# Cross attention: sums of the queries' squares as rows per head, turned by two transposes

### What does this kernel compute?

```python
def rmsnorm(x, g, eps=EPS):
    var = jnp.mean(jnp.square(x), axis=-1, keepdims=True)
    return x * jax.lax.rsqrt(var + eps) * g
...
q = (hidden_states @ Wq).reshape(B, Sq, H, D)
k = (encoder_hidden_states @ Wk).reshape(B, Skv, H, D)
v = (encoder_hidden_states @ Wv).reshape(B, Skv, H, D)
q = rmsnorm(q, gq)
k = rmsnorm(k, gk)
scores = jnp.einsum('bqhd,bkhd->bhqk', q, k) * scale
attn = jax.nn.softmax(scores, axis=-1)
out = jnp.einsum('bhqk,bkhd->bqhd', attn, v)
return out.reshape(B, Sq, H * D) @ Wo
```

### Which lines change?

The sums of a batch become 16 products that accumulate into one 16 x 256 block: the weight of head h is a 128 x 16 tile with ones in column h and zeros elsewhere, and the squares of that head (128 x 256) move. VectorE copies the block to SBUF, two transposes turn it into the 128 x 32 layout of before in another bank, and the means are read from there. The sums go to the start of step 11, ahead of the scores of that step, and the transposes to the end of it, where the sums were; VectorE's copy stands at the start of its step 11. Two buffers and the zeros and ones are set up once.

```diff
-        out += [("sums", b, 0)] if s == 11 else []
+        out += [("sums", b, 0), ("means", b, 0)] if s == 11 else []
...
         if kind == "sums":
+            return sums_sb(b + 1)
+        if kind == "means":
             return mean(b + 1)
...
+        pick, rows = sb("pick", [P, H, H]), sb("rows", [H, S])
...
                 elif kind == "sums":
                     pe.wait_ge(*q_sq(8 * b + 8))
                     pe.wait_ge(*bank_free(kind, b, i))
+                    if b == 0:
+                        pe.wait_ge(*picked(1))
                     for h in range(H):
-                        for qt in range(2):
-                            last = pe.matmul(out[:, qt * H + h:qt * H + h + 1], sq[:, h, qt * P:(qt + 1) * P], k.ones[:, 0:1], start=True, stop=True)
+                        last = pe.matmul(out[0:H, 0:S], pick[:, h, :], sq[:, h, :], start=h == 0, stop=h == H - 1)
                     last.then_inc(*sums.tick())
+                elif kind == "means":
+                    pe.wait_ge(*sums_sb(b + 1))
+                    pe.wait_ge(*bank_free(kind, b, i))
+                    for qt in range(2):
+                        last = pe.transpose(out[:, qt * H:(qt + 1) * H], rows[:, qt * P:(qt + 1) * P], k.ident[0:H, 0:H])
+                    last.then_inc(*rows_ps.tick())
...
                 m = H * (it - 1) + s
+                if it < NB and s == 11:
+                    piece("sums", it, 0)
                 if 0 <= m < N:
                     score(m)
...
                     for u in pieces(it, s):
-                        piece(*u)
+                        if u[0] != "sums":
+                            piece(*u)
...
+            def take_sums(b):
+                dve.wait_ge(*sums(b + 1))
+                if b:
+                    dve.wait_ge(*rows_ps(b))
+                dve.tensor_copy(rows[:, :], bank("sums", b, 0)[0:H, 0:S]).then_inc(*sums_sb.tick())
...
-                dve.wait_ge(*sums(b + 1))
-                dve.tensor_scalar(rq, bank("sums", b, 0)[:, 0:2 * H], 1.0 / hd, EPS, ALU.mult, ALU.add).then_inc(*mean.tick())
+                dve.wait_ge(*rows_ps(b + 1))
+                dve.tensor_scalar(rq, bank("means", b, 0)[:, 0:2 * H], 1.0 / hd, EPS, ALU.mult, ALU.add).then_inc(*mean.tick())
...
+            dve.memset(pick[:, :, :], 0.0).then_inc(*vc.tick())
+            dve.wait_ge(*vc.now())
+            dve.memset(pick[:, :, :].rearrange("p a b -> p (a b)")[:, 0:H * H:H + 1], 1.0).then_inc(*picked.tick())
...
                 m = H * (it - 1) + s
+                if it < NB and s == 11:
+                    take_sums(it)
                 if 0 <= m < N:
                     largest(m)
```

More of the change, by code:

```diff
@@ L2588, in l2_cross @@
     squared, k_sum, sums, mean, root, scaled = k.sig("squared"), k.sig("k_sum"), k.sig("sum_ps"), k.sig("mean_square"), k.sig("root"), k.sig("head_scaled")
+    sums_sb, rows_ps, picked = k.sig("sum_taken"), k.sig("max_turned"), k.sig("cleared")
     kt_ps, kt_sb, vo_ps, vo_sb = k.sig("stack_turned"), k.sig("stack_dve"), k.sig("vo_ps"), k.sig("vo_taken")
@@ L2782, in at_act @@
                             take_queries(b, i)
-                        elif kind == "sums":
+                        elif kind == "means":
                             take_root(b)
@@ L2869, in at_dve @@
                     for kind, b, i in todo:
-                        if kind == "sums":
+                        if kind == "means":
                             means(b)
```

### What did one profiled run look like?

One profiled execution on the slowest core, in us unless ns is written; L12 is line 12 of the kernel. 1 busy time (PEld: TensorE's weight loads), 2 busy tenths in 40 slices (PEclk: granted clock), 3 DMA queues, 4 the chain that ended last, 5 costly groups with the idle time before them and its releaser, 6 DMA issues. The chain is left out here.

```text
span 2791.5 us, 35700 instructions
## 1 busy us (share of the span) xinstructions
PE 2100.1 (75%) x12825; PEld 1478.7 (53%) x12872; DVE 1581.8 (57%) x3073; ACT 1107.5 (40%) x2234; POOL 1007.5 (36%) x1048
## 2 busy tenths in 40 slices
PE   6676735999974888856525688878999968797755
PEld 2333313776754777743303344546888845554444
DVE  6877674444444555545687655544546555455466
ACT  3255415555432444422264144542444434312534
POOL 2766501666536656651152033321233212100012
PEclk8756767999987999988757878978999989799787
DMA  3222100000004444420100000011000000010000
GB/s 134 72 57 56 39 21 28 18 12 22 9 1 155 159 159 155 155 71 15 45 0 37 2 3 3 3 54 46 1 1 1 1 1 2 2 39 7 2 37 15
DMA packets 48431, 114.59 MB, mean 41 GB/s; under 512 B 5472, under 2 KB 18144, under 8 KB 46976
## 3 DMA queue, kind: packets, MB, share of 16 engines
q1 hardware_dynamic: 46720, 108.10, 12.0%
q0 software_dynamic: 1536, 4.20, 0.5%
HBM read 100.09 MB, written 11.14 MB: 40 GB/s over the span
## 5 line engine op out<-in xcount | busy, mean ns | idle before, releaser
L1717 POOL TENSOR_SCALAR l0f_probs<-l0f_probs,l0f_tot 128x128 f32<-128x128 f32 (+1 forms) x256 | 190.8, 766 | 134.1 <-DVE l0f_tot L1671 133.9
L1939 PE MATMUL ps<-l0f_xh,l0f_wh 128*128 128x256 f32 x480 | 147.9, 308 | 49.6 <-DVE l1x_dBu L594 28.3
L1200 DVE TENSOR_REDUCE l2a_a_max<-ps 128x6 f32<-128x768 f32 x128 | 119.4, 954 | 87.6 <-PE ps L1052 87.0
L2889 POOL TENSOR_TENSOR l2x_probs<-l2x_probs,l2x_rc 128x512 f32<-128x512 f32 x64 | 66.6, 1041 | 265.1 <-DVE l2x_rc L2804 265.1
L1256 POOL TENSOR_SCALAR_AFFINE_SELECT l2a_a_probs<-l2a_a_probs 128x256 f32<-128x256 f32 (+1 forms) x192 | 88.5, 485 | 172.8 <-ACT l2a_a_probs L1162 150.9
L2054 POOL TENSOR_TENSOR l0f_wl<-l0f_raw,l0f_wh 128x1024 fp32r<-128x1024 f32 x60 | 141.8, 2376 | 17.3 <-ACT l0f_wh L1979 17.2
L1941 PE MATMUL ps<-l0f_xh,l0f_wl 128*128 128x256 f32 x480 | 139.8, 291 | 0.0
L1601 ACT ACTIVATE l0f_probs<-ps,l0f_neg 128x128 f32<-128x128 f32 (+1 forms) x256 | 104.6, 426 | 88.3 <-DVE l0f_neg L1661 88.3
L1940 PE MATMUL ps<-l0f_xl,l0f_wh 128*128 128x256 f32 x480 | 139.5, 291 | 0.0
L619 POOL TENSOR_TENSOR l1x_y<-l1x_y,l1x_hc 128x512 f32<-128x512 f32 x64 | 80.8, 1284 | 126.4 <-DVE l1x_hc L610 126.4
L1939 PEld LDWEIGHTS ps<-l0f_xh,l0f_wh 128*128 128x128 f32 x480 | 95.4, 199 | 57.4 <-issue 31.8
(11 more groups left out here) (758 smaller groups left out, 5919.6 us busy)
## 6 DMA issues: line engine op xcount, KB each, us to landing
l0f_raw<-in_e_l0f SPq DMA_DIRECT2D x60, 512.0 KB, 3.8
l0x_bc<-scratch_bc SPq DMA_DIRECT2D x32, 512.0 KB, 4.8
l0f_raw_d<-in_e_l0f SPq DMA_DIRECT2D x60, 256.0 KB, 3.7
scratch_rows<-zero SPq DMA_DIRECT2D x1, 3840.0 KB, 19.0
l0f_xb<-scratch_rows SPq DMA_DIRECT2D x15, 256.0 KB, 4.1
scratch_results<-l0f_yb SPq DMA_DIRECT2D x15, 256.0 KB, 4.4
l0f_slab<-in_g_l0f SPq DMA_DIRECT2D x8, 448.0 KB, 3.5
l1f_raw<-in_w_l1f SPq DMA_DIRECT2D x1, 3072.0 KB, 10.2
```

The lines of the kernel that those rows point to most:

```text
L1200: dve.tensor_reduce(M[:, 2 * half:2 * half + 2, j, :], src.rearrange("p a (c n) -> p a c n", c=NB_), AX.X, ALU.max).then_inc(*unit_max.tick())
L1717: last = pool.tensor_scalar(pr[:, u % 3, a, r], pr[:, u % 3, a, r], tot[:, u % 3, qt, a:a + 1], None, ALU.mult)
L1939: pe.matmul(out, hi, xh[:, j % 2, c, :], start=c == 0, stop=False)
```

### How fast was the old version?

| | |
|---|---|
| time, median of 3 runs | 2777.11 us (2775.63 to 2784.5) |
| the profiled execution: time, span | 2792.75 us, 2791.5 us |
| TensorE matmul, weight load | 2100.1 us (75%), 1478.7 us (53%) |
| VectorE, ScalarE, GpSimd | 1581.8 us (57%), 1107.5 us (40%), 1007.5 us (36%) |
| mean granted TensorE clock | 0.839 |
| scores of one head at a clock of 1.00 (2 products of 256 columns) | 1.03 us |
| wait of VectorE for the sums, all 4 batches | 57.5 us |

### What was expected?

Bound: TensorE, its sums heading an unoverlapped chain in batch 0 and holding the loop up in batches 1 to 3. Batch 0's gain, the later batches' small net saving and the clock: about 5 us from 2777, so 2772 us, range 2764 to 2784.

### What happened to the run time?

The edit hardly moved the run time (-0.23%).

The changed kernel took 2774.34 us (median of 16 runs, 2772.69 to 2777.7), the kernel before 2780.58 us over 16 runs beside it (2775.63 to 2787.81). The ratio is 0.9977 with a 95% interval of 0.9969 to 0.9984: faster, by 6.2 us.

A forecast was written before the change was run, and what follows sets the result against it.

The forecast's parts named there:

- the mechanism: Sums of all batches: 32 loads with one-column products give way to 16 streaming products that should keep the upper clock level.
- The sizes of the products: New sums: 16 products of 256 columns take 7.0 to at most 7.9 us; copy, transposes and hand-overs about 1.0 us.
- Batch 0's path to the means: First batch, nothing overlapping: sums, copy and transposes together end sooner than the old 9.62 us sums, gaining about 1.5 us.
- The wait for the last square: Batches 1 to 3: sums moved ahead of the scores wait for the last square, costing TensorE about 1.3 us.
- The gain of each later batch: Batches 1 to 3: 1.9 us saved in the sums, mostly eaten by the wait, plus 0.5 to 1 us from the clock.
- Batch 0 behind its sums: First batch, after the sums: streaming products keep the upper clock level, worth up to 2 us.
- The way to the other side: Sums at the lower clock take about 14 us instead of 9, some 5 us more per batch; slower by over 0.3%: 0.14.

### Why was the prediction right?

Forecast were 2772 us and a gain of 5; measured were 2774.34 and 6.2, beside a kernel before that took 2780.58 us and not 2777. The time, the direction and the mechanism held, and one term was too small. That the gain came out so near is luck in part: the terms that the forecast named add up to anything from 4.8 to 8.3 us, and in the profiles the cross attention gained 10.6.

**The main cause.** The kernel got faster because its sums no longer give away TensorE's upper clock. In the kernel before, the 32 loads with one-column products let the granted clock fall from 1.00 to 0.50 inside the sums of every batch, so that these took 8.78 to 11.13 us and the scores behind them 2.05 us instead of 1.03. With the 256-column products the clock stayed at 1.00 and the sums took 7.07 us. The old sums' length times their mean clock is 6.9 to 7.1 us in every batch, so at 1.00 they would have been as short: the work saved on TensorE is worth next to nothing. That it is the clock and not the smaller number of products is shown by the kernel before with all 128 columns of ones moving behind the same loads: clock 1.00, sums 7.31 us, cross attention 16.1 us shorter, ratio 0.9947 (0.9928 to 0.9967).

**The sizes of the products.** Forecast were 7.0 to 7.9 us for the 16 products, from a group of four matmuls of 256 columns in 1.99 us, and about 1.0 us for copy, transposes and hand-overs; the trace has 7.07 and 0.9. (That group makes two query heads in two halves of the contraction, not four heads; the sum goes by its four matmuls, which is right.) Batch 0's path to the means was forecast to shrink by 1.5 us; it went from 9.74 to 7.98, by 1.8.

**The wait for the last square.** As the sums were moved ahead of the step's scores, TensorE was to wait for the last square, forecast 1.3 us in each later batch; measured 1.18.

**The gain of each later batch.** The forecast had 1.9 us saved in the sums, most of them eaten by the wait of 1.3, and 0.5 to 1 us from the clock, so 1.1 to 1.6 us for a batch. This is the term that was mis-sized. It was worked out from batch 1 alone, where the first rescaling of keys indeed came only 0.8 us sooner after the last square (13.96 to 13.16 us). In batches 2 and 3 the clock had fallen earlier in the sums, these had lasted 11.13 and 10.21 us, and the rescaling came 3.1 and 2.2 us sooner. In the two profiles the cross attention shrank by 10.6 us, not 5.

**Batch 0 behind its sums.** The forecast had up to 2 us there from the clock. It brought 1.3 us in the four turns of the keys (from the first rescaling to the last 11.83 us before, 10.53 after); the clock fell in the middle of them after all.

**The way to the other side.** The clock not being held by a 16-column weight, with sums of some 14 us and 2797 us in all, did not happen: 1.00 in all four batches.

**The earlier place of the sums** was counted as the wait above, but what the new form would give without it was not asked. With the changed form put back at the end of the step, the cross attention took 368.7 us instead of 371.3, and the ratio was 0.9945 (0.9923 to 0.9966) against 0.9977 (0.9969 to 0.9984). In the profiles the parts add up: new form at the old place -13.2 us, the earlier place +2.6, together -10.6. Of the 2.6 us, 2.0 are TensorE's idle time: at the old place it stands 0.50 us for the copy in each later batch, at the earlier one 1.18 us for the square.

**Open:** the median moved by 6.2 us where the profiled cross attentions differ by 10.6. The timed executions leave no trace, but a mean granted clock each, from which the time at the lower level can be estimated (twice the share that the clock lacks, times the span). With 128 columns of ones it comes to 831 us in the median, against 873 for the kernel before beside it, so 42 us less, near the 44 by which it fell in the cross attention of the profiles. With the change it comes to 843 us, but the clocks of the kernel before beside it are not on record. Between profiled executions, stages of identical code differ by several us along with their time at the lower clock (length and time at 0.50 in us; the feed-forward of the first layer, the one behind the cross attention, and the self-attention behind that; the last row is the second of two profiles):

```
kernel                    first layer's ffn   ffn behind   attention behind
before                    897.7 (184)         278.7 (75)   138.0 (55)
the change                892.9 (176)         278.3 (75)   137.8 (55)
128 columns of ones       893.9 (177)         273.6 (65)   138.1 (55)
change at the old place   897.4 (184)         274.3 (68)   134.7 (48)
```

Such shifts can add to or take from what a change gives in its own stage, and which of them the timed executions had is not known. For the same reason the 11 us by which the change's median lies above that of its form at the old place (4 us in a second set of times), which were not timed side by side, are not all put down to the place.

### What carries over to other kernels?

When TensorE is busy without a break and still slow, look at the granted clock of that stretch and at the operations just behind it, in every repetition of the stretch and not in one. Widening the moving side of narrow products behind loads that have to be made anyway was free here (7.31 us for 128 columns, 8.78 to 11.13 for one) and worth about as much as reshaping the computation (ratio 0.9947, against 0.9938 and 0.9945 for the new form at the same place). And an operation of the engine that holds the loop up is best issued once its input is there, behind work that does not need that input: moved ahead of the scores, the sums made TensorE stand some 1.2 us in each batch.

### What did the hardware show?

The profile's busy share did not tell the cases apart. TensorE was busy for 8.80 of 8.80 us in one-column sums whose clock averaged 0.81, and for 7.30 of 7.30 us with 128 columns, at 1.00. The Trainium skill, page "TensorE: Matmul & The Clock Gate", section "What's actually happening", says that the throttled state is the default and that activity releases it, by how busy the engine has been; the two levels, 1.00 and 0.50, agree with this trace, but the busy time of the rows is not that measure, as these two windows show.

A load of 16 columns left a record of 97 ns, one of 128 columns 192 ns (medians, at the upper clock). The Trainium skill, the same page, section "LDWEIGHTS (loading the stationary operand)", has the load's time in proportion to its columns; these records differ by two to one only where the columns differ by eight to one, so their length is not in proportion to the columns. In the sums little hung on it: 16 products of 256 columns with the narrow loads took 7.07 us, 32 of 128 columns with the wide ones 7.31.
